# Stores of a normalise, MLP and patch-filter kernel issued from GpSimd's queue, loads from SP's

**Profiler page.** How to read it: one execution, slowest core, us unless ns; L and a number is a source line. 1 busy time by engine, 2 the same in 40 slices (tenths; PEclk the granted TensorE clock), 3 DMA queues, 4 the chain that set the end, 5 groups by cost and what they waited for, 6 DMA issues and landing times.

```text
span 319.6 us, 6559 instructions; the slowest of 8 cores (315.4 to 319.6 us)
## 1 busy us (share of the span) xinstructions
PE 267.4 (84%) x2932; PEld 108.8 (34%) x2932; DVE 165.8 (52%) x249; ACT 174.6 (55%) x167; POOL 2.1 (1%) x6
## 2 busy tenths in 40 slices
PE   0200078999999999999999999999999999969973
PEld 0000076733333333333333333333333333334352
DVE  0678979803443333443333466666666565382464
ACT  1200000088777778777788866666666555626720
POOL 0100000100000000000000000000000000000000
PEclk9999999999999999999999999999999999979987
DMA  7999999800000000000000056888797899993136
GB/s 172 308 338 336 336 334 297 287 2 0 2 0 2 0 2 3 0 2 0 2 2 0 2 175 217 245 273 270 210 279 240 244 294 310 289 330 129 68 120 276
DMA packets 12124, 51.11 MB, mean 160 GB/s; under 512 B 1344, under 2 KB 1344, under 8 KB 10176
## 3 DMA queue, kind: packets, MB, share of 16 engines
q1 hardware_dynamic: 11952, 50.34, 49.7%
q10 hardware_dynamic: 144, 0.36, 0.4%
HBM read 33.91 MB, written 16.78 MB: 159 GB/s over the span
## 4 chain that ended last, share of the span: by engine, by line
PE 69%; DMA 26%; DVE 2%; SPq 1%; issue 1%; DVEq 0%; ACT 0%
PE hps L406 31%; PE yps L422 22%; DMA image<-x 17%; PE zps L422 9%; DMA out<-sums 6%; DMA sums<-xo 3%; PE yps L443 3%; PE hps L474 2%; PE zps L463 1%; PE hps L463 1%; DVE image L335 1%; DVE sums L343 1%; SPq L197 1%; PE yps L463 1%; PE zps L443 0%
## 5 line engine op out<-in xcount | busy, mean ns | idle before, releaser
L243 ACT ACTIVATE hid<-hps,small 128x1024 f32<-128x1024 f32 x127 | 138.8, 1114 | 91.5 <-PE hps L406 91.4
L406 PE MATMUL hps<-image,w1scaled 64*64 64x512 f32 x1016 | 128.6, 594 | 0.0
L335 DVE STREAM_TRANSPOSE image<-ysb 128x512 f32<-128x512 f32 x64 | 64.0, 1046 | 114.9 <-ACT ysb L253 112.4
L422 PE MATMUL yps<-hid,small 64*64 64x512 f32 x768 | 92.8, 589 | 0.3 <-DVE sums L343 0.3
L406 PEld LDWEIGHTS hps<-image,w1scaled 64*64 64x64 f32 x1016 | 37.5, 133 | 69.9 <-issue 65.3
L422 PEld LDWEIGHTS yps<-hid,small 64*64 64x64 f32 x768 | 29.6, 133 | 53.9 <-issue 52.3
L356 DVE BATCH_NORM_STATS2 stats<-image 128x6 f32<-128x512 f32 x64 | 39.4, 680 | 15.5 <-DMA image<-x 15.5
L474 PE MATMUL hps<-wconv 128*128 128x128 f32 x114 | 18.3, 319 | 30.2 <-DVE stats L356 30.2
L253 ACT ACTIVATE ysb<-yps,small 128x1024 f32<-128x1024 f32 x23 | 25.6, 1111 | 27.2 <-issue 27.2
L422 PE MATMUL zps<-hid,small 64*64 64x512 f32 x256 | 33.2, 589 | 0.0
L474 PEld LDWEIGHTS hps<-wconv 128*128 128x128 f32 x114 | 16.4, 217 | 33.6 <-issue 30.0
(11 more groups left out here) (39 smaller groups left out, 41.8 us busy)
## 6 DMA issues: line engine op xcount, KB each, us to landing
image<-x SPq DMA_DIRECT2D x15, 1024.0 KB, 12.4
sums<-xo SPq DMA_DIRECT2D x24, 512.0 KB, 6.9
out<-sums SPq DMA_DIRECT2D x24, 512.0 KB, 7.2
image<-xo SPq DMA_DIRECT2D x8, 512.0 KB, 9.4
out<-image SPq DMA_DIRECT2D x7, 512.0 KB, 3.7
image<-x SPq DMA_DIRECT2D x1, 512.0 KB, 12.1
image<-x SPq DMA_DIRECT2D x2, 256.0 KB, 8.3
out<-image SPq DMA_DIRECT2D x2, 256.0 KB, 3.3
```

What stands on the lines that cost most here:

```text
L243: nc.scalar.activation(hid[:, u % KEPT], h_of(u), ACT.Gelu, bias=b1[:, u % SETS:u % SETS + 1]).then_inc(gelu_done, 1)
L335: V.transpose(turned(TWO * j + a), ysb[:, j % 2, a]).then_inc(transposed, 1)
L406: last = T.matmul(h[there, i], w1scaled[own, s * C:(s + 1) * C], image[own, TWO * j + a], start=True, stop=True)
L422: last = T.matmul(y[own, h], w2[there, s], hid[there, u % KEPT, i], start=s == 0, stop=s == SETS - 1)
```

**Timings so far.**

| | before |
|---|---|
| time, median of 3 runs | 320.46 us (318.63 to 321.02) |
| the profiled execution's own time | 321.48 us |
| its span (slowest core, core 3) | 319.6 us |
| spans of the 8 cores | 315.4 to 319.6 us |
| TensorE busy | 267.4 us (84%) |
| ScalarE busy | 174.6 us (55%) |
| VectorE busy | 165.8 us (52%) |
| GpSimd busy | 2.1 us (1%) |
| DMA moved | 51.11 MB, mean 160 GB/s |
| chain that ended last | PE 69%, DMA 26%, DVE 2% |
| store of a burst result, issue to landing | 7.2 us (median of 24) |
| load into the ring, issue to landing | 6.9 us (median of 24) |

**Reference program.**

```python
x = x + conv(_gn(x))                        # _gn: 32 groups of 2 channels, no affine part
# conv:
h = gelu(einsum('bchw,oc->bohw', v, w1) + b1)      # 64 -> 256 channels, exact gelu
y = einsum('bchw,oc->bohw', h, w2) + b2            # 256 -> 64 channels
yf = rfft2(patches_4x4(y), norm='ortho') * cweight # one complex filter per channel
y = irfft2(yf, norm='ortho')                       # back in place
```

**Change tried.** GpSimd's program, which so far ends with the power for the normalisation, now issues all stores, each behind the add that makes it, and holds the final waits. SP issues only loads: for each n it waits until store n has landed, then loads n + 4 into the ring and, from n = 16 on, n + 8 into `image`.

```diff
@@ SP @@
             for n in range(RING):
                 load_sums(n)
-            for n in range(LAST):
-
-                sp.wait_ge(z_added, n + 1)
-                sp.dma_start(out[:, n], sum_of(n)).then_inc(x_out[n % SUMS], 16)
-                if 1 <= n <= IN_BURSTS - RING:
-
-                    sp.wait_ge(x_out[(n - 1) % SUMS], 16 * ((n - 1) // SUMS + 1))
-                    load_sums(n - 1 + RING)
-                if IN_BURSTS - SUMS <= n < GROUPS - SUMS:
+            for n in range(IN_BURSTS):
+
+                sp.wait_ge(x_out[n % SUMS], 16 * (n // SUMS + 1))
+                if n < IN_BURSTS - RING:
+                    load_sums(n + RING)
+                if n >= IN_BURSTS - SUMS:
 
                     load_sums(n + SUMS)
-            for ch in range(CH):
-
-                sp.wait_ge(z_added, LAST + 1 + ch)
-                sp.dma_start(out[:, LAST, ch], sum_of(LAST)[:, ch]).then_inc(x_out[LAST % SUMS], 16)
-            for k in range(SUMS):
-
-                sp.wait_ge(x_out[k], 16 * ((LAST + 1) // SUMS + (CH - 1 if k == LAST % SUMS else 0)))
@@ GpSimd @@
             nc.gpsimd.tensor_tensor(rstd[:], var[:], nhalf[:], ALU.pow).then_inc(rstd_ready, 1)
+
+            for n in range(LAST):
+
+                pool.wait_ge(z_added, n + 1)
+                pool.dma_start(out[:, n], sum_of(n)).then_inc(x_out[n % SUMS], 16)
+            for ch in range(CH):
+
+                pool.wait_ge(z_added, LAST + 1 + ch)
+                pool.dma_start(out[:, LAST, ch], sum_of(LAST)[:, ch]).then_inc(x_out[LAST % SUMS], 16)
+            for k in range(SUMS):
+
+                pool.wait_ge(x_out[k], 16 * ((LAST + 1) // SUMS + (CH - 1 if k == LAST % SUMS else 0)))
```

**After the run.** Slower: a run takes 2.0% more time than it did.

The changed kernel takes 325.49 us (median of 4 runs, 323.85 to 327.05) beside 319.54 us for the kernel before: a ratio of 1.020, 95% interval 1.0151 to 1.0249. It is slower: the whole interval lies above 1. Medians count every execution, while ratios and their intervals are taken only from executions in the faster of the chip's two clock states, so a ratio need not be the quotient of the medians beside it. The profiled execution took 327.05 us, the longest of the four, with a span of 325.3 us on core 1.

What follows compares the result with a forecast made beforehand. TensorE was taken to bound the result-storing stretch, except near its end, where the ring of four result tiles does. The sum was 320.5 - 2.9 + 0.5, about 318.1 us; predicted 318.0 us, range 315.0 to 321.5.

Steps and rivals of the forecast that it cites:

- A store no longer waits in SP's queue: Near the burst stretch's end, a store waited for SP after its add; GpSimd's queue would not wait, saving 2.1 us.
- the last load is 1 to 1.5 us quicker: Last ring load: image loads move behind landings, so one 512 KB transfer fewer competes, an estimated 1 to 1.5 us.
- TensorE gets 2.2 of its 2.8 idle microseconds back, and part of the clock: Near the ring's end: 2.2 of 2.79 idle us, plus about half of 1.4 us clock cost; 2.9 us gained.
- The tail costs half a microsecond: After the last add, the last stores' issue and landing lie on the path; issuing from GpSimd costs 0.5 us more.
- The way to a slower kernel: GpSimd stores take 4 us longer from add to landing; ring and tail lose, about 326 us; slower by over 1%: 0.13.

**Why the prediction was wrong.**

The forecast was 318.0 us, with a range of 315.0 to 321.5; the time is 325.49 us against 319.54 before. The main cause is the ring of four result tiles near its end: with stores and loads in two queues instead of one ordered queue, the store and the load of the ring's last turn land later. On the mean of the cores that store took 10.47 us instead of 9.33 and that load 9.50 instead of 7.97, and TensorE and VectorE wait for them. With GpSimd storing the burst results alone, and SP the last 8 as before, the kernel was still 1.27% slower (323.31 beside 319.69 us). With the roles exchanged, SP storing and GpSimd loading (but for the first four loads), it was 1.06% slower (325.43 beside 322.46 us). The second cause is the end: GpSimd's drain, a 2.76 us instruction that closes its program, makes the time behind the last landing 2.78 us longer on every core.

- **A store no longer waits in SP's queue, worth 2.1 us.** Right in kind, and nearly in size for the last turn: from the end of the add to the store's issue it was 1.76 us there on the mean of the cores, and is 0.29 now. But only few stores had such a wait. The store of the turn before went out 0.03 us behind its add, and GpSimd takes 0.3 us every time.
- **The store takes as long as before (a change put at nothing), and the last load is 1 to 1.5 us quicker, because one transfer fewer competes.** This step failed and turned the sign. The last load took 1.5 us more on the mean (7.97 to 9.50) and 2.6 us more between the slowest cores (8.67 to 11.26); the store ahead of it took 1.1 us more (9.33 to 10.47). Together that is more than the 1.5 us gained at the issue, so the last turn grew from 19.07 to 20.28 us, and the one before it from 15.35 to 16.80. The forecast counted transfers queued ahead, as in one queue, and not what runs at once. It is not GpSimd's slowness at storing: with SP storing and GpSimd loading, the first four loads apart, the same two transfers took 9.86 and 9.81 us. The Trainium skill, "DMA: Bandwidth & Descriptors", section "Issuing engines are not separate DMA queues", says that transfers from any issuing engine run on the same 16 DMA engines and interleave, and that several issuers save sequencer time only. The trace agrees in that the 1.5 us at the issue are all that the second queue took off the last turn. Why the landings grew by more than that stays open: from 257 to 283 us the DMA engines of the eight cores moved 291 GB/s on the mean instead of 309, so they were not simply fuller, and two queues without GpSimd's were not tried.
- **TensorE gets 2.2 of its 2.8 idle microseconds back, and part of the clock.** The opposite: on the slowest core it was idle 4.15 us in that stretch, and the granted clock in the 10 us behind it was 0.66 instead of 0.86. Moving four loads into the image behind the ring's last load undid it: 319.69 us with all else as changed, beside 319.69 before (ratio 1.0027). The DMA engines had no idle time to give: before the change their share of that stretch, 257 to 283 us, was already 0.99, and the forecast's own row for its last 10 us showed 1.00; that was the row to read.
- **The tail costs half a microsecond.** Mis-sized, and no row stood behind the figure. Issue and landing cost nothing more: from the end of the last add to the last landing the mean is 4.31 us before and 4.15 after. But the program now ends with GpSimd's drain, 2.76 us, where SP's took 7 ns; the whole tail grew by 2.6 us on the mean. With only 9 transfers from GpSimd the drain was 0.80 us and the time rose by 0.16%, which is not clear of the noise; both fit a drain that goes with how much GpSimd has issued.
- **The way to a slower kernel: each store lands 4 us later, 326 us.** The time came close to that by luck. The ring did lose, but no store was 4 us later on the mean: those of results 8 to 15 landed 1.1 us later, that of 19 1.1 us, and those of 20 to 23 1.6 us sooner. The last stores were no slower either; the tail grew by the drain.

Why the time rose by more than the ring's mean does: the cores' mean burst stretch grew by 1.3 us, the longest by 2.6. Neighbouring cores (0 and 1, 2 and 3, ...) differed by 0.2 to 1.6 us in the profiled execution before and by 2.9 to 5.3 after, while the means of the four pairs after the change stayed within 0.6 us of each other (96.4 to 97.0 us). The spread goes with the ring: with only the burst stores from GpSimd it was 2.5 to 5.3 us, with only the last 8 results 0.3 to 2.2. Whether one neighbour is served at the other's cost was not tested.

**What to carry to other kernels.**

Where a buffer ring waits for transfers and the DMA engines are already busy, 0.99 of the stretch here, a second queue for its stores can buy no more than the time that the first queue's issuer waits, and here it lost more at the landings; read how full the DMA engines are in that stretch before counting transfers. Read the very turn that the last add waits for, too: the means over four results show a load that hardly changed (7.73 to 7.62 us) where the last one took 1.5 us more. A transfer that nobody needs yet, as the loads into the image here, should not be issued beside the last turns of a ring: to move four of them made the kernel before 1.1% faster. And see which engine closes the program: GpSimd's drain of 2.76 us lay behind everything here, SP's took 7 ns.

**What the runs showed that was not expected.**

GpSimd's drain at the end of its program took 2.756 us on all eight cores behind 33 transfers and 0.796 us behind 9, where it began 0.26 us after the last of them had landed. In the three kernels in which it began before that landing, behind 24, 28 and 32 transfers, it ended 1.03, 1.19 and 1.35 us after it, again alike on all cores. So there it lasted past the landing, and by some 41 ns longer for each transfer more, a straight line over three counts; between 9 and 33 transfers it is 82 ns each. Why the two differ no run shows.

In the kernel with SP storing and GpSimd loading, four loads of 512 KB were issued at 60 us, beside TensorE's first dense products. The granted clock fell from 1.00 to 0.81 of 2.4 GHz at about 66 us, while TensorE was busy without a gap, and was 0.81 from 70 to 210 us on all eight cores; the kernel took 351 us. With these four loads issued by SP from about 51 us on, behind the image, the clock was 1.00 in the same stretch. Only the placing and the issuer of the four loads were changed between the two; what in it the clock answers to was not tried.
